# A new order inside a written-out chunk, and other buffers for a gated recurrence, in a fused two-layer kernel

## The chip, the cores and the metric

One core of one Trainium2 chip runs the whole program in one launch. The metric is the device time of that launch in microseconds (us), median of the runs. In the profile PE is TensorE (PEld its weight loads), DVE is VectorE, ACT is ScalarE, POOL is GpSimd and SP the engine that issues the transfers. A tag such as L1188 is a line of the kernel's source, before the change.

## The reference, cut to what matters

Two layers act on 2 x 1024 tokens of 128 features. The first one's sequence mixer takes the first half of the launch and is not touched here. What the change touches is the first layer's memory lookup and the whole second layer:

```python
# layer 0, memory: 8 heads, 2 x 32 keys, the best 8 of each side, the best 8 of the pairs
s, i = top_k(sim, 8)                        # sim from batch-normed tokens and keys
scores, pk = top_k(all pair sums, 8); idx = i_x * 32 + i_y at pk
o = gelu(inputs @ key_in[idx]) * softmax(scores);  y = sum over o * key_out[idx]
# layer 1, gated recurrence (on x concatenated with 16 position features)
dx = x @ W_dx + b_dx;  xh = sqrt(1 - sigmoid(a_logit)**2) * (x @ W_x + b_x)
gate_x, gate_a = sigmoid(xh @ W_gx + b_gx), sigmoid(xh @ W_ga + b_ga)
a = gate_a * sigmoid(a_logit)
h_t = a_t * h_(t-1) + sqrt(1 - a_t**2) * (gate_x * xh)_t
attn = (dx + h @ W_o + b_o) / 2
# layer 1, experts: 4 of the 8 can be chosen, the best 2 weighted, hidden width 704
out = sum over experts of weight_e * (silu(x @ w1_e) * (x @ w3_e)) @ w2_e
```

## The kernel before, in words

After the first layer's mixer, `memory_and_second_layer` works through the 2048 tokens in 4 chunks of 512. Chunk j does, for its own tokens, the end of the memory lookup (a scatter by one-hot matrices), the second layer's norm, its recurrence and its experts; in between it does the beginning of the lookup for the next chunk n = j + 1 (choice of the best pairs, the one-hot matrices) and, near its end, the first search for chunk n2 = j + 2. A prologue does these steps for the first chunks.

Every engine has its own list of instructions, written out by hand in the order in which it runs them, and the lists wait for each other by semaphores. In PE, ACT and DVE a loop `Fori` runs the chunk twice (j = 0, 1) and two written-out copies follow; in POOL and SP the loop runs three times and one copy follows.

The steps that matter here, in the order of a chunk:

- DVE `totals_and_cells`: 16 sums `total` (L1123) of the scatter's two parts, each after an ACT eviction (L946) and each followed by a POOL product (L919). Between the sums it puts `numbers` (L1075, L1076), four blocks of `cells` (L1086) and four of `best` (L1098) of chunk n. Then `places` (L1107) and `choose`.
- PE `mixed` (L1419), DVE `normed` (the norm of layer 1), PE's transposes, `dense` (L1388, memory scores for chunk n, evicted by ACT with Gelu), the product for xh (L1466, L1467), the routing logits (L1469), the products for dx (L1476, L1477) and the two gate products (L1480).
- ACT turns the gate products into `gx` and `ga` (Sigmoid, L995), squares `ga` into `root` (L997) and takes the square root (L999). ACT loads a function table (ACT_TABLE_LOAD) where the function changes its set.
- DVE `select` (L1143 to L1164) finds the chosen cells of chunk n; PE `turn` (L1395, L1398) transposes them; DVE `one_hots` (L1170 to L1199) makes the one-hot matrices from them: `cone` and `rone` by comparison (L1188), `cw` by a product (L1199). DVE `recur` (L1229 to L1244) does the logits, the gated input and the scan of the recurrence; it stands before `one_hots`.
- The experts: PE `hidden` (L1428) makes 22 tiles in two passes of 11; ACT evicts each with Silu and Copy (L969, L970), POOL multiplies the two (L911). PE `outputs` (L1445, L1447) follows each pass. ACT's Exp of the routing logits (L1002) and `weights` (L957, L959) stand after the first three tiles, and so does PE's `turn`.
- DVE `gate` (L1249 to L1281) makes the routing weights, `add_up` (L1288) sums the experts, `find` (L1062, L1069) searches for chunk n2 what PE `similar` (L1381) made, `finish` (L1297) closes the chunk. PE's last product of a chunk is h times W_o (L1503).

`xh`, `gx`, `ga` and `root` lie in four tiles of the experts' buffer `hid` (the 8th to the 11th), so ACT's 8th Silu waits for the scan (`h_ok`).

Of the kernel before, what the change touches and what calls it, by code (L numbers as in the profile page):

```python
# [11 lines left out]
ALU = mybir.AluOpType  # L12
# [3 lines left out]
P = 128  # L16
# [705 lines left out]
TG = CH // P  # L722
# [24 lines left out]
LRU_TILE = TILES - 4  # L747
# [3 lines left out]
LINKS = 19  # L751


def memory_and_second_layer(nc, io, t, m):
# [5 lines left out]
    with ExitStack() as ctx:  # L760
# [75 lines left out]
        xh, gx, ga, root = (hid[:, LRU_TILE + k] for k in range(4))  # L836
# [24 lines left out]
        lg_mm, lg_ok, exp_ok = sem("lg_mm"), sem("lg_ok"), sem("exp_ok")  # L861
        xh_mm, xh_ok, gate_mm, gate_ok, sq_ok, root_ok, h_ok = (
# [7 lines left out]
        with nc.Block() as block:  # L870
            @block.sync
            def _(sp):
# [20 lines left out]
                with sp.Fori(0, STEPS - 1) as j:  # L893
                    store(j)
                    load(j + 1)
                store(STEPS - 1)

            @block.gpsimd
            def _(pool):
# [21 lines left out]
                with pool.Fori(0, STEPS - 1) as j:  # L921
                    products(j)
                    hidden(j)
                products(STEPS - 1)
                hidden(STEPS - 1)

            @block.scalar
            def _(act):
# [43 lines left out]
                def chunk(j, n, n2):  # L972
# [23 lines left out]
                    act.wait_ge(gate_ok, 2 * j + 2)  # L996
# [27 lines left out]
                with act.Fori(0, STEPS - 2) as j:  # L1024
                    chunk(j, j + 1, j + 2)
                chunk(STEPS - 2, STEPS - 1, None)
                chunk(STEPS - 1, None, None)

            @block.vector
            def _(dve):  # L1030
# [60 lines left out]

                def best(x, link, after):
# [32 lines left out]
                def totals_and_cells(j, n, made):  # L1125
# [40 lines left out]
                def one_hots(n, made):  # L1166
# [11 lines left out]
                    dve.wait_ge(hi_ok, 2 * n + 2)  # L1178
                    link(nc.vector.tensor_tensor(wp[:, 1], wr[:, :, None].to_broadcast(twice), wp[:, 0], ALU.subtract))
                    after()  # L1180

                    def halves(x, cols):
                        return x.rearrange("p t (c x) -> p t c x", x=2), cols // 2

                    for dst, cols, idx, span in ((cone, 2 * CC, cb, P), (rone[:], RR, rb, RPIECE)):
                        for t0 in range(0, PAIRS * P, span):
                            out, half = halves(dst[:, t0:t0 + span], cols)
                            last = nc.vector.tensor_tensor(out, idx[:, t0:t0 + span, None, :].to_broadcast([P, span, half, 2]),  # L1188
                                                           iota_r[:, 0:cols].rearrange("p (c x) -> p c x", x=2)[:, None].to_broadcast([P, span, half, 2]),
                                                           ALU.is_equal)  # L1190
                    link(last)
# [107 lines left out]
                def chunk(j, n, n2):  # L1299
# [9 lines left out]
                    if n is not None:  # L1309
                        select(n, made)  # L1310
# [329 lines left out]
```

## Time and profile before

| what | us |
|---|---|
| median of 3 runs | 1114.64 (1114.09 to 1117.61) |
| the profiled execution | 1111.18 |
| its span, first to last instruction | 1109.3 |
| PE busy | 859.1 (77%) |
| DVE busy | 842.7 (76%) |
| ACT busy | 626.9 (57%) |
| POOL busy | 500.7 (45%) |

Times in rows count from the start of the span. The four chunks fill the span from about 625 us to its end; everything ahead of them keeps its instructions but for two or three moved ones. A busy share is a mean over stages with different limits. TensorE's granted clock (PEclk) has two levels, 1.2 and 2.4 GHz: 1.00 in a row is the upper one throughout, 0.50 the lower one.

### The profile page before, as it was taken

The page shows a single profiled execution, that of the slowest core. Times are in us where ns is not written, and L with a number is a line of the kernel's source. Part 1 is how long each engine was busy: PE and PEld are TensorE (multiplying, and loading weights), DVE is VectorE, ACT ScalarE, POOL GpSimd, SP SyncE. Part 2 cuts the span into 40 slices and gives each one's busy share as a digit, 9 for nine tenths or more (in the row PEclk, how much of TensorE's full clock was granted, in tenths as well). Part 3 has the DMA queues.
Part 4 walks back from the last instruction along what each step waited for, and adds up shares of the span by engine and source line. Part 5 has one row for each costly group of instructions (what it writes and reads, how often), then busy time and mean ns, then how long its engine had stood idle before and what let it go on. Part 6 is the DMA issues. An engine that isn't in the chain of part 4 may idle for free.

```text
span 1109.3 us, 14539 instructions
## 1 busy us (share of the span) xinstructions
PE 859.1 (77%) x4736; PEld 501.7 (45%) x4736; DVE 842.7 (76%) x2216; ACT 626.9 (57%) x1119; POOL 500.7 (45%) x298
## 2 busy tenths in 40 slices
PE   2777639889889889883431588997799888997998
PEld 2323324444444444463210453666355653675465
DVE  5676468999999999935789986997699986942201
ACT  4366779999999999942130237232644137332532
POOL 0022207998999999930000214524165215542333
PEclk9888858999999999997565598997999898998799
DMA  2133242252253241103400000000000000000000
GB/s 84 40 122 110 79 132 77 58 133 77 57 133 95 58 117 55 38 1 130 174 1 0 2 1 1 1 1 21 0 0 0 21 1 0 1 22 1 0 1 10
DMA packets 21998, 51.49 MB, mean 46 GB/s; under 512 B 3902, under 2 KB 10977, under 8 KB 21545
## 3 DMA queue, kind: packets, MB, share of 16 engines
q1 hardware_dynamic: 21929, 50.66, 15.5%
q8 instruction: 32, 0.52, 0.2%
q14 instruction: 37, 0.30, 0.1%
HBM read 39.90 MB, written 10.75 MB: 46 GB/s over the span
## 4 chain that ended last, share of the span: by engine, by line
issue 25%; PE 16%; POOL 9%; ACT 2%; DVE 1%; POOLq 0%; DVEq 0%; ACTq 0%
POOL hid L911 5%; PE hps L1428 4%; PE sps L1428 3%; POOL gg L919 3%; PE sim L1447 2%; PE yps L1447 2%; PE yps L1419 1%; PE yps L1445 1%; PE sim L1445 1%; PE sps L1410 0%; PE sim L1477 0%; PE sim L1476 0%; PE sps L1388 0%; DVE sm L1123 0%; PE hps L1480 0%
## 5 line engine op out<-in xcount | busy, mean ns | idle before, releaser
L625 POOL TENSOR_TENSOR hc<-hst,cb 128x1024 f32<-128x1024 f32 x128 | 300.0, 2373 | 52.2 <-DVE hst L587 50.8
L587 DVE TENSOR_TENSOR_SCAN hst<-dA,dbx 128x1024 f32<-128x1024 f32 x128 | 286.0, 2271 | 9.3 <-issue 5.7
L911 POOL TENSOR_TENSOR hid<-hid,h 128x512 f32<-128x512 f32 x88 | 135.9, 1554 | 218.5 <-ACT h L970 218.4
L558 ACT ACTIVATE prod<-uT,BT 128x256 f32<-128x256 f32 x442 | 188.4, 494 | 4.4 <-PE dbx L507 3.9
L507 PEld LDWEIGHTS dbx<-ident,prod 128*128 128x128 f32 x1024 | 112.7, 143 | 147.8 <-DVE hst L587 90.6
L507 PE MATMUL dbx<-ident,prod 128*128 128x128 f32 x1024 | 142.3, 283 | 41.1 <-DVE hst L587 27.1
L569 ACT ACTIVATE dA<-dtr,Au 128x1024 f32<-128x1024 f32 x128 | 145.4, 1136 | 1.5 <-DVE hst L587 1.4
L531 PE MATMUL yps<-hc,red 128*64 128x512 f32 x512 | 137.9, 618 | 3.4 <-POOL hc L625 3.4
L919 POOL TENSOR_TENSOR gg<-sm,gg 128x256 f32<-128x256 f32 x64 | 46.5, 736 | 173.0 <-DVE sm L1123 172.5
L1428 PE MATMUL hps<-x2T,w 128*128 128x512 f32 x176 | 89.7, 634 | 12.3 <-ACT hid L995 10.7
L1188 DVE TENSOR_TENSOR rone<-ecell,iota_r 128x2048 f16<-128x2048 f16 x64 | 98.7, 1614 | 0.0
L1428 PE MATMUL sps<-x2T,w 128*128 128x512 f32 x176 | 86.3, 614 | 8.4 <-ACT h L970 8.4
L969 ACT ACTIVATE hid<-sps 128x512 f32<-128x512 f32 x44 | 26.3, 598 | 83.5 <-PE sps L1428 78.2
L946 ACT ACTIVATE ev<-sps 128x256 f32<-128x256 f32 x64 | 24.4, 383 | 86.3 <-PE sps L1410 85.6
L1410 PE MATMUL sps<-cw,rone 128*128 128x32 f16 x1024 | 50.1, 216 | 26.5 <-DVE sm L1123 25.8
L190 POOL TENSOR_TENSOR u_t<-dt_t,xc 128x1024 f32<-128x1024 f32 x6 | 16.7, 2804 | 110.2 <-DVE dt_t L347 110.2
L1428 PEld LDWEIGHTS hps<-x2T,w 128*128 128x128 f32 x176 | 34.7, 201 | 60.4 <-issue 38.9
L1410 PEld LDWEIGHTS sps<-cw,rone 128*128 128x128 f16 x1024 | 44.0, 113 | 33.8 <-DVE sm L1123 31.6
L1428 PEld LDWEIGHTS sps<-x2T,w 128*128 128x128 f32 x176 | 33.7, 197 | 51.9 <-issue 32.5
L1288 DVE SCALAR_TENSOR_TENSOR xc<-yps,xw,xc 128x128 f32<-128x128 f32 x32 | 9.0, 343 | 46.4 <-PE yps L1447 46.1
L1447 PE MATMUL sim<-w,hid 128*128 128x128 f32 x320 | 44.2, 285 | 0.0
L1447 PE MATMUL yps<-w,hid 128*128 128x128 f32 x320 | 44.2, 285 | 0.0
(241 smaller groups left out, 1401.2 us busy)
## 6 DMA issues: line engine op xcount, KB each, us to landing
cb<-scr_c SPq DMA_DIRECT2D x64, 256.0 KB, 4.0
dtr<-scr_dt SPq DMA_DIRECT2D x32, 256.0 KB, 5.6
scr_xc<-xc SPq DMA_DIRECT2D x8, 512.0 KB, 3.6
scr_dt<-dt_t SPq DMA_DIRECT2D x8, 512.0 KB, 4.6
xch<-scr_xc SPq DMA_DIRECT2D x8, 512.0 KB, 4.9
w<-w_dram SPq DMA_DIRECT2D x1, 2816.0 KB
w<-w_dram SPq DMA_DIRECT2D x1, 1408.0 KB
scr_x<-x SPq DMA_DIRECT2D x2, 512.0 KB, 3.2
```

The lines of the kernel that those rows point to most:

```text
L507: last = nc.tensor.transpose(dbx[k % 2][:, n * P:(n + 1) * P], prod[:, g % NP, n, q].rearrange("t i e -> t (i e)"), t["ident"][:])
L531: last = nc.tensor.matmul(yps[q // 2][E64 * j:E64 * j + E64, cols], m["red"][:], hc[:, (k + j) % NHC, cols], start=False, stop=(p == NPAIR ...
L558: ins = nc.scalar.activation(out, u_, ACT.Copy, scale=b_)
L569: nc.scalar.activation(dA[:, k % NA], m["dtr"][:, q], ACT.Exp, scale=m["Au"][:, u, QE * p + q:QE * p + q + 1]).then_inc(dA_ok, 1)
L587: nc.vector.tensor_tensor_scan(hst[:, k % NH], dA[:, k % NA], dbx[k % 2][:], 0.0, ALU.mult, ALU.add).then_inc(scan_ok, 1)
L625: nc.gpsimd.tensor_tensor(hc[:, k % NHC], hst[:, k % NH], cb[:, g % NC_], ALU.mult).then_inc(hc_ok, 1)
L911: nc.gpsimd.tensor_tensor(h, h, h3[:, i % 2], ALU.mult).then_inc(hid_ok, 1)
L919: nc.gpsimd.tensor_tensor(g, sm[:, k % NSM], g, ALU.mult).then_inc(p_ok, 1)
L1188: last = nc.vector.tensor_tensor(out, idx[:, t0:t0 + span, None, :].to_broadcast([P, span, half, 2]), iota_r[:, 0:cols].rearrange("p (c x) ...
L1410: last = nc.tensor.matmul(sps[k % 2][:, :, :, :, s].rearrange("r w b c -> r (w b c)"), rone[:, tok], cw[:, tok].rearrange("p w c -> p (w c ...
L1428: ins = nc.tensor.matmul(hbank[i % 2][w], w13[:, w, p, k * P:(k + 1) * P], x2T[:], start=True, stop=True)
L1447: last = nc.tensor.matmul(ybank[q][:, g], hid[:, k, blk], w2[:, p, k], start=False, stop=(k == tile0 + FULL - 1))
```

## The change

All engines' loops over the chunks are now written out, four copies each. `xh` and `root` lie in the buffer `ev` of the scatter's evictions, `gx` and `ga` in the buffer `sm` of its sums. On DVE `numbers` and `cells` of a chunk come one chunk earlier, after the last `find`; `recur` is cut into `logits`, `gated` and the rest, and `one_hots` into `indices`, `columns`, `rows` and `weighted`, and the parts are put in another order. On ACT the square, the root and the Exp come between the two passes of the experts, and a new semaphore `gx_ok` keeps the square (which overwrites `xh`) behind the gated input. On PE the gate products and the rest of `dense` come ahead of the logits and dx, and `turn` ahead of the experts.

```diff
-LRU_TILE = TILES - 4
+NUMBER_LINKS = 2
...
-        xh, gx, ga, root = (hid[:, LRU_TILE + k] for k in range(4))
+        xh = root = ev[:].rearrange("r a b c s -> r (a b c s)")
+        gx, ga = (sm[:, 2 * k:2 * k + 2].rearrange("r a b c s -> r (a b c s)") for k in range(2))
...
-                with pool.Fori(0, STEPS - 1) as j:
+                for j in range(STEPS):
                     products(j)
                     hidden(j)
-                products(STEPS - 1)
-                hidden(STEPS - 1)
...
@@ scalar: hidden
                         act.wait_ge(h1_mm, HT * j + i + 1)
-                        if i == LRU_TILE:
-                            act.wait_ge(h_ok, j + 1)
...
@@ scalar: chunk, after the two sigmoids
-                    act.wait_ge(gate_ok, 2 * j + 2)
+                    hidden(j, 0, EARLY)
+                    if n is not None:
+                        weights(n)
+                    hidden(j, EARLY, TILES)
+                    act.wait_ge(lg_ok, j + 1)
+                    nc.scalar.activation(w8[:, :, 0:XE], w8[:, :, 0:XE], ACT.Exp).then_inc(exp_ok, 1)
+                    act.wait_ge(gx_ok, j + 1)
                     nc.scalar.activation(root, ga, ACT.Square, scale=a_col[:, 0:1]).then_inc(sq_ok, 1)
                     act.wait_ge(sq_ok, j + 1)
                     nc.scalar.activation(root, root, ACT.Sqrt, scale=-1.0, bias=1.0).then_inc(root_ok, 1)
-                    hidden(j, 0, EARLY)
-                    act.wait_ge(lg_ok, j + 1)
-                    nc.scalar.activation(w8[:, :, 0:XE], w8[:, :, 0:XE], ACT.Exp).then_inc(exp_ok, 1)
-                    if n is not None:
-                        weights(n)
-                    hidden(j, EARLY, HT)
+                    hidden(j, TILES, HT)
                     act.wait_ge(hid_ok, HT * (j + 1))
...
@@ vector
+                def all_cells(n):
+
+                    link, after = links(n, step_ok, PER, [0])
+                    numbers(n, link)
+                    for x in range(len(CELL_BLOCKS)):
+                        cells(x, link, after)
...
                     for k in range(SB):
                         total(j, k)
-                        if k == 1:
-                            numbers(n, link)
-                        elif 2 <= k < 2 + len(CELL_BLOCKS):
-                            cells(k - 2, link, after)
-                        elif 2 + len(CELL_BLOCKS) <= k < 2 + len(CELL_BLOCKS) + TG:
-                            best(k - 2 - len(CELL_BLOCKS), link, after)
+                        if 2 <= k < 2 + TG:
+                            best(k - 2, link, after)
...
+                def gated(j):
+
+                    dve.wait_ge(gate_ok, 2 * j + 2)
+                    nc.vector.tensor_tensor(gx, gx, xh, ALU.mult).then_inc(gx_ok, 1)
...
@@ vector: chunk
-                    made, made2 = [0], [0]
+                    made, made2 = [NUMBER_LINKS], [0]
...
                     if n is not None:
                         select(n, made)
+                    logits(j, link, after)
+                    if n is not None:
+                        indices(n, made)
+                        columns(n, made)
+                    gated(j)
+                    if n is not None:
+                        rows(0, PAIRS * P)
+                        weighted(n, made)
                     recur(j, link, after)
-                    if n is not None:
-                        one_hots(n, made)
                     gate(j, link, after)
                     add_up(j, 0)
                     add_up(j, 1)
...
                     add_up(j, 2)
                     if n2 is not None:
                         find(n2, 3)
+                        all_cells(n2)
                     add_up(j, 3)
                     finish(j)
...
@@ tensor: chunk, after the product for xh
-                    for g in range(TG):
-                        last = nc.tensor.matmul(sim[1][:, g * XE:(g + 1) * XE], x2T[:, g * P:(g + 1) * P], gwT[:], start=True, stop=True)
-                    last.then_inc(lg_mm, 1)
                     if n is not None:
                         dense(n, GI + 1, GI + 2)
-                    for g in range(TG):
-...
-                        nc.tensor.matmul(out, pe_T[:, blk], wdx2[:], start=False, stop=False, skip_group_check=True)
                     pe.wait_ge(xh_ok, j + 1)
                     for k, bank in enumerate((hps[1][:], yps[:].rearrange("p n d -> p (n d)"))):
                         nc.tensor.matmul(bank, wg[:, k], xh, start=True, stop=True).then_inc(gate_mm, 1)
                     if n is not None:
                         dense(n, GI + 2, CC)
+                    for g in range(TG):
+                        last = nc.tensor.matmul(sim[1][:, g * XE:(g + 1) * XE], x2T[:, g * P:(g + 1) * P], gwT[:], start=True, stop=True)
+                    last.then_inc(lg_mm, 1)
+                    for g in range(TG):
+...
+                    if n is not None:
                         pe.wait_ge(g_ok, CC * n + CC)
+                        turn(n)
                     pe.wait_ge(gate_ok, 2 * j + 2)
                     hidden(j, 0, EARLY)
-                    if n is not None:
-                        turn(n)
                     hidden(j, EARLY, TILES)
```

## Rows read from the trace of the kernel before

**Rows 1.** Stretch, length; busy PE, PEld, DVE, ACT, POOL (x instructions); PEclk; DMA.

```profile
670.00:696.00 26.00, 23.75 (x51) 10.12 (x52) 21.15 (x19) 18.38 (x30) 16.23 (x9) 0.87 0.00 1
```

**Rows 2.** DVE in order of time: first sums of chunks 0, 1, 3; start, length.

```profile
625.41 0.73 DVE L1123 TENSOR_TENSOR sm<-sps,ev 128x256 f32<-128x256 f32 x2
...
750.70 0.76 DVE L1123 TENSOR_TENSOR sm<-sps,ev 128x256 f32<-128x256 f32 x2 [2.38 <-issue]
...
993.09 0.83 DVE L1123 TENSOR_TENSOR sm<-sps,ev 128x256 f32<-128x256 f32 x2
```

**Rows 3.** DVE: numbers and cells in the prologue; last sums of chunks 1, 3.

```profile
553.25 0.29 DVE L1075 TENSOR_SCALAR i<-i 128x256 f32<-128x256 uint32 x1
...
555.47 0.28 DVE L1086 TENSOR_TENSOR ecell<-i,i 128x128 f16<-128x128 f32 x1
...
766.24 0.42 DVE L1123 TENSOR_TENSOR sm<-sps,ev 128x256 f32<-128x256 f32 x1 [0.39 <-ACT ev L946]
...
884.58 0.73 DVE L1098 MAX8 sc<-cand 128x8 f32<-128x20 f32 x8
...
1004.12 0.89 DVE L1123 TENSOR_TENSOR sm<-sps,ev 128x256 f32<-128x256 f32 x2 [0.68 <-ACT ev L946]
```

**Rows 4.** PE in order of time, chunk 0: start, length, idle before.

```profile
657.18 1.06 PE L1469 MATMUL sim<-gwT,x2T 128*128 128x4 f32 x8
...
670.08 3.07 PE L1428 MATMUL hps<-x2T,w 128*128 128x512 f32 x4 [3.27 <-ACT hid L995]
...
677.03 0.38 PE L1395 MATMUL trps<-ident,wp 128*128 128x128 f32 x2
...
683.23 2.57 PE L1428 MATMUL sps<-x2T,w 128*128 128x512 f32 x4 [2.16 <-ACT h L970]
...
695.42 0.48 PE L1445 MATMUL yps<-w,hid 64*128 64x128 f32 x2
...
728.89 1.88 PE L1381 MATMUL hps<-weff,xb 128*128 128x512 f32 x4
...
745.28 1.06 PE L1503 MATMUL sim<-wo,hT 128*128 128x128 f32 x8
```

**Rows 5.** ACT in order of time, chunk 0.

```profile
678.34 1.28 ACT L1002 ACT_TABLE_LOAD   x1
...
711.06 0.60 ACT L969 ACTIVATE hid<-sps 128x512 f32<-128x512 f32 x1 [13.84 <-PE sps L1428]
```

**Rows 6.** DVE in order of time, chunk 0.

```profile
664.89 0.17 DVE L1229 TENSOR_REDUCE z_col<-sim 128x4 f32<-128x16 f32 x1
...
670.06 0.69 DVE L1234 TENSOR_TENSOR hid<-hid 128x512 f32<-128x512 f32 x1 [4.70 <-ACT hid L995]
...
673.81 1.22 DVE L1244 TENSOR_TENSOR_SCAN hT<-hid 128x512 f32<-128x512 f32 x1
...
718.72 0.17 DVE L1249 TENSOR_REDUCE z_col<-w 128x4 f32<-128x32 f32 x1
...
731.84 0.13 DVE L1053 COPY mark<-off 128x1 f32<-128x1 f32 x1
...
736.30 0.14 DVE L1053 COPY mark<-off 128x1 f32<-128x1 f32 x1
```

**Rows 7.** DVE's one-hot work: prologue (584, 602 us) and chunk 0 (683 us).

```profile
584.43 18.25 DVE L1188 TENSOR_TENSOR rone<-ecell,iota_r 128x2048 f16<-128x2048 f16 x16
602.71 4.90 DVE L1199 TENSOR_TENSOR cw<-cw,wp 128x1024 f16<-128x1024 f16 x8
...
683.82 15.52 DVE L1188 TENSOR_TENSOR rone<-ecell,iota_r 128x2048 f16<-128x2048 f16 x7
```

**Rows 8.** POOL in order of time, chunk 0: first and second pass of the experts.

```profile
689.83 10.64 POOL L911 TENSOR_TENSOR hid<-hid,h 128x512 f32<-128x512 f32 x5 [0.39 <-ACT h L970]
...
723.38 1.30 POOL L911 TENSOR_TENSOR hid<-hid,h 128x512 f32<-128x512 f32 x1 [0.45 <-ACT h L970]
```

**Rows 9.** Busy time by engine in a stretch of chunk 3; columns as in group 1.

```profile
1024.00:1032.00 8.00, 8.00 (x22) 5.17 (x22) 0.41 (x3) 0.71 (x1) 0.00 (x0) 0.50 0.00 0
```

More of the change, by code:

```diff
@@ L861, in memory_and_second_layer @@
         lg_mm, lg_ok, exp_ok = sem("lg_mm"), sem("lg_ok"), sem("exp_ok")
+        gx_ok = sem("gx_ok")
         xh_mm, xh_ok, gate_mm, gate_ok, sq_ok, root_ok, h_ok = (
@@ L891, in store @@
                     sp.wait_ge(out_ok, 16 * (j + 1))
-                with sp.Fori(0, STEPS - 1) as j:
+                for j in range(STEPS):
                     store(j)
-                    load(j + 1)
-                store(STEPS - 1)
+                    if j + 1 < STEPS:
+                        load(j + 1)
             @block.gpsimd
@@ L919, in products @@
                         nc.gpsimd.tensor_tensor(g, sm[:, k % NSM], g, ALU.mult).then_inc(p_ok, 1)
-                with pool.Fori(0, STEPS - 1) as j:
+                for j in range(STEPS):
                     products(j)
                     hidden(j)
-                products(STEPS - 1)
-                hidden(STEPS - 1)
             @block.scalar
@@ L1023, in _ @@
                 normed(1)
[L1024 to L1027, printed above, removed]
+                for j in range(STEPS):
+                    chunk(j, j + 1 if j + 1 < STEPS else None, j + 2 if j + 2 < STEPS else None)
             @block.vector
@@ L1164, in select, with indices @@
                     nc.vector.tensor_reduce(esel, eq[:, :, 0:NCELL // 2], AX.X, ALU.add).then_inc(eqr_ok, 1)
-                def one_hots(n, made):
+                def indices(n, made):
                     link, after = links(n, step_ok, PER, made)
@@ L1177, in one_hots @@
                     link(nc.vector.tensor_scalar(cb, ci[:, :, None].to_broadcast(twice), off[:], None, ALU.add))
-                    dve.wait_ge(hi_ok, 2 * n + 2)
[L1179 to L1190, printed above, removed]
@@ L1191, in one_hots, with halves, one_hot @@
-                    link(last)
+                    after()
+                def halves(x, cols):
+                    return x.rearrange("p t (c x) -> p t c x", x=2), cols // 2
+                def one_hot(dst, cols, idx, t0, t1):
+                    out, half = halves(dst[:, t0:t1], cols)
+                    return nc.vector.tensor_tensor(out, idx[:, t0:t1, None, :].to_broadcast([P, t1 - t0, half, 2]),
+                                                   iota_r[:, 0:cols].rearrange("p (c x) -> p c x", x=2)[:, None].to_broadcast([P, t1 - t0, half, 2]),
+                                                   ALU.is_equal)
@@ new lines, in columns, with rows, weighted @@
+                def columns(n, made):
+                    link, after = links(n, step_ok, PER, made)
+                    for t0 in range(0, PAIRS * P, P):
+                        last = one_hot(cone, 2 * CC, cb, t0, t0 + P)
+                    link(last)
+                def rows(first, last):
+                    for t0 in range(first, last, RPIECE):
+                        one_hot(rone[:], RR, rb, t0, t0 + RPIECE)
+                def weighted(n, made):
+                    link, after = links(n, step_ok, PER, made)
+                    dve.wait_ge(hi_ok, 2 * n + 2)
+                    link(nc.vector.tensor_tensor(wp[:, 1], wr[:, :, None].to_broadcast([P, PAIRS * P, 2]), wp[:, 0], ALU.subtract))
@@ L1223, in normed, with logits @@
                                                 ALU.subtract, ALU.mult).then_inc(x2_ok, 1)
-                def recur(j, link, after):
+                def logits(j, link, after):
                     dve.wait_ge(lg_mm, j + 1)
@@ L1363, in _ @@
                 select(0, first)
-                one_hots(0, first)
+                indices(0, first)
+                columns(0, first)
+                rows(0, PAIRS * P)
+                weighted(0, first)
                 PER.append(first[0])
@@ L1367, in _ @@
                     find(1, g)
-                with dve.Fori(0, STEPS - 2) as j:
-                    chunk(j, j + 1, j + 2)
-                chunk(STEPS - 2, STEPS - 1, None)
-                chunk(STEPS - 1, None, None)
+                all_cells(1)
+                for j in range(STEPS):
+                    chunk(j, j + 1 if j + 1 < STEPS else None, j + 2 if j + 2 < STEPS else None)
             @block.tensor
@@ L1523, in _ @@
                     similar(1, g)
-                with pe.Fori(0, STEPS - 2) as j:
-                    chunk(j, j + 1, j + 2)
-                chunk(STEPS - 2, STEPS - 1, None)
-                chunk(STEPS - 1, None, None)
+                for j in range(STEPS):
+                    chunk(j, j + 1 if j + 1 < STEPS else None, j + 2 if j + 2 < STEPS else None)
 def position_rows():
```

13 lines of the change are left out of this document (7 added, 6 removed).

## The prediction

> **What bounds the kernel now.** I read the chain of waits first, to see where the chunks lie, then DVE's list in order of time, since its first sum marks the start of a chunk: 625.41, 750.70 and 993.09 us for chunks 0, 1 and 3 [rows 2]. Chunk 0 thus takes 125.3 us, of which the last 2.38 are an idle time of DVE that nothing releases, at the place where the loop goes back [rows 2]. Then busy times by stretch: in the experts' first pass of chunk 0, PE is busy for 23.75 of 26.00 us and DVE for 21.15, so neither alone sets the pace; POOL's 16.23 lie beside both [rows 1]. Then each engine's list, for the waits inside a chunk:
>
> - PE has no gap from the logits (657.18) up to 666.81, waits 3.27 for ACT's sigmoids, begins the experts at 670.08, and loses 2.16 more at 683.23, where ACT loads tables for Exp and again for Silu and runs `weights`. The first `outputs` begin at 695.42 [rows 4, 5].
> - DVE ends `select` at 664.9, waits 4.70 for the same sigmoids, runs the recurrence, and gets to `rone` only at 683.82 [rows 6, 7]. From there on it is late for the rest of the chunk: the searches begin at 727.4 (one 4.46 before 731.84), although PE needs nothing more from DVE until its own end at 746.3 [rows 4, 6].
> - The `rone` comparisons take 1.14 each alone (18.25 by 16) but 2.22 beside POOL's products (15.52 by 7), and POOL's products 2.13 (10.64 by 5) in place of 1.30 [rows 7, 8]. This slowing is mutual, and it sets the pace of the first pass.
>
> At the end of chunk 0 DVE closes at 748.3 (750.70 less the 2.38), PE at 746.3: DVE trails by 2.0 [rows 2, 4]. In chunks 2 and 3, which search for nothing, PE's list decides the end.
>
> **The change, part by part.** The sum is made against the profiled execution, 1111.18 us (span 1109.3, so 1.9 around it). The median of the runs shown is 3.5 higher.
>
> *Cells one chunk earlier.* In the prologue `numbers` and `cells` cost 2.5 us alone (553.25 to 555.75) [rows 3]. For chunk 1 they now stand ahead of the first sum of chunk 0, with nothing to hide them: **+2.5** once. For chunks 2 and 3 they stand at the end of chunks 0 and 1, counted below.
>
> *Sums without cells.* Chunk 1's sums take 16.0 us (750.70 to 766.66) with numbers, cells and bests between them; chunk 3's, with nothing between, 11.9 (993.09 to 1005.01) [rows 2, 3]. Four bests of 0.73 stay, which costs nothing if ACT's evictions hide them and 2.9 if not [rows 3]: 11.9 to 14.8, the middle being 13.4. `mixed` waits for POOL's last product and moves along. **-2.6** in each of chunks 0 to 2, -7.8 (ends -3.6 and -12.3).
>
> *Experts begin earlier.* From 657.18 PE does the same products as before in another order, 9.63 us of work to 666.81, plus `turn`, at most two transposed pairs of 0.38 [rows 4]: the experts can begin at 667.6 in place of 670.1. Their other wait is for the sigmoids. The gate products and the last of `dense` now come before logits and dx, so ACT's table load (1.28, as the one at 678.34 [rows 5]) and its two sigmoids run while PE does logits, dx and `turn`; if that cover failed, the 3.27 would come back. `turn` also waits for `select`, which ended at 664.9 [rows 6], ahead of the 666.8 at which PE comes to it: 1.9 to spare, and both move by the same 2.6. **-2.5** in each of chunks 0 to 2, -7.5 (ends 0 and -9).
>
> *First pass of the experts.* Before, 25.3 us from 670.08 to 695.42 [rows 4]. Gone are the square's and the root's table loads ahead of the first Silu and those for Exp and back. What sets the pace now is POOL beside `rone`, which comes so early that all tiles meet DVE's half-precision work. I take DVE's 2.22 per tile [rows 7]: the first tile reaches POOL some 3.0 after the start (1.9 of matmul, 1.1 of ACT), the eleventh 22.2 later, and before, `outputs` began 2.9 ahead of POOL's last tile (700.47 less 2.13 is 698.3) [rows 8]. That is 22.3, **-3.0** per chunk, -9.0. Ends: no gain if POOL gets slower than that, and 19.7 (11 tiles at the second pass's 1.79, ten from 711.06 to 728.89 [rows 4, 5]), -5.6 per chunk.
>
> *Square, root and Exp between the passes.* ACT idles 13.84 there [rows 5]. Three table loads of 1.28 and three short operations of 0.2 to 0.7 make 5.4: nothing, with 8 to spare. The new wait for `gx_ok` has the root and the second pass's evictions queued behind it on ACT, but the gated input is done on DVE some 20 us earlier. The scan waits for the root and comes after `rone`: later still.
>
> *DVE's chain.* `turn` at 666.8; before, 6.8 us lay between `turn` (677.03) and `rone` (683.82) [rows 4, 7], plus the gated input, 0.69: `rone` at 674.3, less 2.6 is 671.7. POOL's first pass lasts until 691.6, for nine comparisons at 2.22; seven follow at 1.14: 699.7. The products for `cw` fall into POOL's pause, 4.90 as in the prologue [rows 7], with the remainder of the weights 5.6: 705.3. Rest of the recurrence at most 4.3 (670.06 to 675.03 less 0.69), gate and two sums 8.7 (718.72 to 727.4), first search 4.46 [rows 6]: 722.8. PE has the second search's input ready at 665.0 + 22.3 + 34.4 (before: 695.42 to 729.8 [rows 4]) = 721.7. The two are even, so neither gives the other's gain away.
>
> *End of chunks 0 and 1.* From there PE needs 16.5 (729.8 to 746.3). DVE needs three searches, 13.4, the cells, 2.5, and sums with the finish, 3.1 (736.30 to 748.3 less two searches) [rows 2, 6]: 19.0. It trails by 2.5 in place of 2.0: **+0.5** each, +1.0 (ends 0 and +5).
>
> *Loops written out.* The 2.38 at the way back goes [rows 2]: **-2.4**. Chunk 2, a first copy of its code already before, is what the new copies look like. SP's transfers keep their order and the store is followed by 20 us in which nobody needs the load.
>
> *Chunk 3.* No `dense`, no one-hots: PE's work up to the experts keeps its length. Only the stall for Exp inside the first pass goes, of which chunk 0 shows 2.16 with `weights` in it [rows 4]: **-1.3** (ends 0 and -2.2).
>
> *Buffers.* Nothing: the 8th Silu's wait for the scan was over long before (scan at 675.0 [rows 6]), and `ev` and `sm` are free once `mixed` has begun.
>
> Sum: +2.5 - 7.8 - 7.5 - 9.0 + 1.0 - 2.4 - 1.3 = **-24.5**. The profiled execution would take 1086.7, the median 1090.
>
> **The rivals.** *POOL and DVE alternate strictly.* If the two never overlap at all, a tile costs 1.30 + 1.14 = 2.44 [rows 7, 8]: the first pass 24.5, a gain of 0.8 in place of 3.0, and DVE's chain gets later by about 3, one more than PE, at the end of chunks 0 and 1. That gives back 6.6 + 2: 1099. For it: now all eleven tiles meet DVE. Against it: five tiles in 10.64 are already what an overlap of such tiles costs, and it is less. The Trainium skill, page "SBUF — State Buffer", section "Who interferes with whom", calls the port pair of VectorE and GpSimd an exclusive lock, which a VectorE `tensor_tensor` with both inputs in SBUF also contends for. By that rule the sum would be this rival's 1099; the trace's 2.13 to 2.22 agrees with the lock's direction, not with all of its size.
>
> *Nothing gained.* DVE was the one that was late, and if its chain kept its length (`rone` at 2.22 for all 16, 17 longer than alone [rows 7]; cells no longer hidden) only chunk 2 and the loop would gain, while the cells cost: about 1111 to 1117. Against it: the pause of 13.84 between POOL's passes [rows 5] is now certain to hold the tail of this work.
>
> *Slower: the lower clock.* In chunk 3 TensorE stands at the lower level while busy for 8.00 of 8.00 us [rows 9], so work alone did not lift it there at once. If the new order, with `turn` waiting for DVE, let the clock fall to it between xh and the experts, the 10.4 us of PE work there would take twice as long: +31 over three chunks, 1121. It decides only if all three chunks fall; with two the result is still 1111. Against it: the gap of 3.27 ahead of the experts, after which the first tile took 3.07 [rows 4], is what goes.
>
> *More than forecast.* Bests wholly hidden and the experts at PE's pace where PE decides: 1077 to 1083.
>
> **How the numbers follow.** A difference under 0.3% (3.3 us) can't be told from none. Chances: the forecast 0.56 (its own range 1083 to 1096), strict alternation 0.20, more than forecast 0.11, nothing gained 0.06, the lower clock 0.07. The range takes in the first three: 1079 to 1104. Faster 0.87, same 0.06, slower 0.07.
>
> **What would show it.** DVE's sums of chunks 0 to 2 span 13 to 14 us. PE has no idle time over 1 us ahead of the experts. The first pass takes 22 to 23 us, and POOL's tiles in it 2.1 to 2.2. ACT's square, root and Exp lie in its pause. DVE's `rone` begins about 12 us earlier in the chunk. Chunks 0 and 1 take about 115 us, chunk 2 about 110. I am wrong if PE waits for `select` at `turn`, if POOL's tiles take over 2.4, or if DVE closes chunks 0 and 1 more than 5 us behind PE.

## The result, and the profile after

| | before | after |
|---|---|---|
| median of 5 runs, us | 1115.05 (1114.09 to 1117.61) | 1105.84 (1102.23 to 1107.07) |
| the profiled execution, its span | 1111.18, 1109.3 | 1106.26, 1104.3 |

The change makes the kernel faster, by a ratio of 0.9903 (95% interval 0.9879 to 0.9927): 9.2 us of the 24.5 that were forecast. The time lies 2 us above the forecast's range, 1079 to 1104.

DVE's first sums mark the chunks, as in [rows 2]; columns are start, length, instruction, idle time ahead of it.

```profile
628.34 0.74 DVE L1127 TENSOR_TENSOR sm<-sps,ev 128x256 f32<-128x256 f32 x2
...
749.52 0.74 DVE L1127 TENSOR_TENSOR sm<-sps,ev 128x256 f32<-128x256 f32 x2
...
872.23 0.74 DVE L1127 TENSOR_TENSOR sm<-sps,ev 128x256 f32<-128x256 f32 x2
...
988.38 0.83 DVE L1127 TENSOR_TENSOR sm<-sps,ev 128x256 f32<-128x256 f32 x2
```

Set against the starts of before (625.41, 750.70, 874.80 and 993.09, end at 1109.3), this is where the 5.0 us between the two profiled spans come from, in us:

| | start | chunk 0 | chunk 1 | chunk 2 | chunk 3 | sum |
|---|---|---|---|---|---|---|
| length before | | 125.3 | 124.1 | 118.3 | 116.2 | |
| length after | | 121.2 | 122.7 | 116.2 | 115.9 | |
| measured | +2.9 | -4.1 | -1.4 | -2.1 | -0.3 | -5.0 |
| forecast | +2.5 | -10.0 | -7.6 | -8.1 | -1.3 | -24.5 |

So about 6 us are missing in each of chunks 0 to 2. They are not missing on PE. Its list in chunk 0, to be held against [rows 4]:

```profile
667.42 1.88 PE L1459 MATMUL hps<-x2T,w 128*128 128x512 f32 x4
...
687.67 0.48 PE L1476 MATMUL yps<-w,hid 64*128 64x128 f32 x2
...
725.13 0.46 PE L1476 MATMUL yps<-w,hid 64*128 64x128 f32 x2 [2.11 <-DVE xc L1310]
...
741.23 1.06 PE L1534 MATMUL sim<-wo,hT 128*128 128x128 f32 x8
749.99 3.80 PE L1441 MATMUL sps<-cw,rone 128*128 128x32 f16 x64 [6.76 <-DVE sm L1127]
```

The experts begin without a wait 39.1 us into the chunk (before 44.7), the first pass takes 20.25 (before 25.3, forecast 22.3), and the first `outputs` begin 59.3 into the chunk (before 70.0). In the three chunks PE gained 28.3 up to there, 4 more than its forecast. Then come waits for DVE: 2.11 ahead of the second `outputs`, where before had none, and 6.76 in the next scatter, where before had 3.91. DVE's list shows why:

```profile
667.62 0.42 DVE L1170 CAST cw<-trps 128x256 uint32<-128x256 f32 x1 [1.90 <-PE trps L1429]
...
669.46 3.43 DVE L1186 TENSOR_TENSOR cw<-ecell,iota_r 128x2048 f16<-128x2048 f16 x2
672.82 1.75 DVE L1251 TENSOR_TENSOR sm<-sm,ev 128x512 f32<-128x512 f32 x1
674.50 27.89 DVE L1186 TENSOR_TENSOR rone<-ecell,iota_r 128x2048 f16<-128x2048 f16 x16
...
703.03 9.28 DVE L1214 TENSOR_TENSOR cw<-cw,wp 128x1024 f16<-128x1024 f16 x8
712.23 1.26 DVE L1255 TENSOR_TENSOR carry<-hT,follows 128x1 f32<-128x1 f32 x1
...
715.78 2.25 DVE L1266 TENSOR_TENSOR_SCAN hT<-sm,ev 128x512 f32<-128x512 f32 x1
...
726.18 0.15 DVE L1050 COPY mark<-off 128x1 f32<-128x1 f32 x1
```

and POOL's the reason:

```profile
672.22 21.15 POOL L913 TENSOR_TENSOR hid<-hid,h 128x512 f32<-128x512 f32 x10 [0.41 <-ACT h L968]
704.48 3.25 POOL L913 TENSOR_TENSOR hid<-hid,h 128x512 f32<-128x512 f32 x2 [11.11 <-ACT h L968]
```

POOL's pause is the 11.11 us before 704.48. `rone` fills nearly all of it, and of the products (703.03 to 712.2) only the first 1.4 us lie in it. The rest, and the scan behind it, run beside the second pass. The kernel before had this too: there POOL's pause ended at 712.23, and the products took 8.13.

```profile
712.23 1.46 POOL L911 TENSOR_TENSOR hid<-hid,h 128x512 f32<-128x512 f32 x1 [11.76 <-ACT h L970]
710.66 8.13 DVE L1199 TENSOR_TENSOR cw<-cw,wp 128x1024 f16<-128x1024 f16 x8
```

The first search, due 92.9 into the chunk by the forecast's chain, begins at 97.8, and DVE closes the chunk at 749.5, 7.2 behind PE's last product.

Chunk 2 searches for nothing. There PE itself waits for DVE ahead of the second `outputs`, longer than in chunks 0 and 1:

```profile
970.51 0.76 PE L1476 MATMUL yps<-w,hid 64*128 64x128 f32 x2 [4.59 <-DVE xc L1310]
```

A second thing is new. `mixed`, at the upper clock 7.41 long in each chunk of before, takes 1.6 longer in chunks 1 to 3. PE after, chunks 0 and 1:

```profile
642.55 7.41 PE L1450 MATMUL yps<-ko,gg 128*128 128x128 f32 x64 [1.78 <-POOL gg L921]
...
763.70 8.98 PE L1450 MATMUL yps<-ko,gg 128*128 128x128 f32 x64 [1.82 <-POOL gg L921]
```

and the stretches around it in chunk 1, first of the kernel after, then of the kernel before (columns as in [rows 1]; the third column from the end is the granted clock):

```profile
758.00:763.00 5.00, 3.21 (x85) 2.62 (x81) 2.82 (x12) 2.98 (x7) 4.52 (x8) 1.00 0.01 3
763.00:770.00 7.00, 6.30 (x42) 6.31 (x43) 5.52 (x64) 1.97 (x3) 0.64 (x1) 0.76 0.00 0
770.00:776.00 6.00, 5.38 (x31) 3.60 (x30) 2.88 (x15) 1.30 (x3) 0.00 (x0) 1.00 0.01 1
```

```profile
759.00:767.00 8.00, 6.31 (x124) 5.36 (x121) 5.98 (x43) 3.06 (x8) 6.44 (x10) 0.75 0.00 0
767.00:775.00 8.00, 7.47 (x65) 7.44 (x66) 5.42 (x64) 1.70 (x2) 0.47 (x1) 1.00 0.00 1
```

The scatter's last groups now run at 2.4 GHz with PE busy 3.21 of 5.00 us, and the 1.2 GHz that before lay in the scatter, where PE had time, falls into `mixed`, for which DVE waits.

### The profile page after: what moved, and what is told of

Same layout as the page of the kernel before. It is cut to its first block, busy times and chain, and to the rows that moved or that the text cites. A ratio compares the mean times of both kernels' runs of the same rounds, so it can differ in the third digit from the quotient of the medians.

```text
span 1104.3 us, 14049 instructions
## 1 busy us (share of the span) xinstructions
PE 856.5 (78%) x4736; PEld 503.0 (46%) x4736; DVE 848.4 (77%) x2216; ACT 625.9 (57%) x1118; POOL 505.5 (46%) x298
## 4 chain that ended last, share of the span: by engine, by line
DVE 30%; PE 19%; ACT 2%; issue 1%; POOL 1%; DMA 0%; SPq 0%; DVEq 0%
DVE rone L1186 9%; DVE i L1066 4%; PE yps L1450 3%; DVE cw L1214 3%; DVE s L1059 2%; PE hps L1459 2%; PE sps L1459 2%; PE sps L1419 2%; PE yps L1478 2%; PE sim L1478 1%; PE sps L1441 1%; DVE sm L1127 1%; DVE cw L1186 1%; DVE xc L1310 1%; ACT ev L946 1%
## 5 line engine op out<-in xcount | busy, mean ns | idle before, releaser
L913 POOL TENSOR_TENSOR hid<-hid,h 128x512 f32<-128x512 f32 x88 | 141.6, 1621 | 191.6 <-ACT h L968 190.7
L1186 DVE TENSOR_TENSOR rone<-ecell,iota_r 128x2048 f16<-128x2048 f16 x64 | 101.9, 1665 | 0.0
L1459 PE MATMUL hps<-x2T,w 128*128 128x512 f32 x176 | 85.2, 607 | 0.8 <-ACT h L968 0.7
L1459 PE MATMUL sps<-x2T,w 128*128 128x512 f32 x176 | 83.9, 600 | 0.7 <-ACT h L968 0.7
L1441 PE MATMUL sps<-cw,rone 128*128 128x32 f16 x1024 | 43.6, 204 | 34.4 <-DVE sm L1127 34.1
L1441 PEld LDWEIGHTS sps<-cw,rone 128*128 128x128 f16 x1024 | 38.2, 105 | 41.0 <-DVE sm L1127 38.5
L967 ACT ACTIVATE hid<-hps 128x512 f32<-128x512 f32 x44 | 26.3, 599 | 43.6 <-PE hps L1459 33.5
L1478 PE MATMUL yps<-w,hid 128*128 128x128 f32 x320 | 48.2, 302 | 0.0
```

The source lines that it names most:

```text
L913: nc.gpsimd.tensor_tensor(h, h, h3[:, i % 2], ALU.mult).then_inc(hid_ok, 1)
L967: nc.scalar.activation(hid[:, i % TILES], hbank[i % 2][0], ACT.Silu)
L1186: return nc.vector.tensor_tensor(out, idx[:, t0:t1, None, :].to_broadcast([P, t1 - t0, half, 2]), iota_r[:, 0:cols].rearrange("p (c x) -> ...
L1441: last = nc.tensor.matmul(sps[k % 2][:, :, :, :, s].rearrange("r w b c -> r (w b c)"), rone[:, tok], cw[:, tok].rearrange("p w c -> p (w c ...
L1459: ins = nc.tensor.matmul(hbank[i % 2][w], w13[:, w, p, k * P:(k + 1) * P], x2T[:], start=True, stop=True)
L1478: last = nc.tensor.matmul(ybank[q][:, g], hid[:, k, blk], w2[:, p, k], start=False, stop=(k == tile0 + FULL - 1))
```

## The experiments

Four theories. **A**: DVE's chain is the bound of chunks 0 to 2, and what was put beside POOL's second pass (products, recurrence) took the gain. **B**: the lower clock at `mixed` took it. **C**: the written-out loops cost something. **D**: the move of root and scan is what the change does gain by. All ratios are to the kernel before. Differences between two experiments are of medians; each ratio is known to some 3 us, so a difference under some 4 tells little. By the ratios three differences to the changed kernel that follow, 11.4, 8.6 and 18.0, are 9.3, 6.2 and 13.8.

**POOL's second pass made short.** The multiplication in the second pass is left out but for one of 512 columns; its instructions and semaphores stay.

```diff
-                        h = hid[:, i % TILES]
-                        nc.gpsimd.tensor_tensor(h, h, h3[:, i % 2], ALU.mult).then_inc(hid_ok, 1)
+                        cols = CH if i < TILES else 1
+                        h = hid[:, i % TILES, 0:cols]
+                        nc.gpsimd.tensor_tensor(h, h, h3[:, i % 2, 0:cols], ALU.mult).then_inc(hid_ok, 1)
```

> The changed kernel, but POOL multiplies only the first of the 512 columns in the 11 tiles of the experts' second pass (the other columns of those tiles stay unmultiplied). Theory A (DVE's chain is the bound: the products for cw and the rest of the recurrence fell into POOL's second pass and are slowed there): products 9.3 -> 4.9, recurrence 5.7 -> 2.9, gate 8.2 -> 5.9 us, so DVE closes chunks 0 and 1 some 8 earlier each, and chunk 2's wait of PE (4.6 and the slow stretch behind it) goes: about 1083 to 1087. Rival B (the lower clock of TensorE around the scatter and mixed eats the gain): PE's length unchanged, at most 3 faster than the changed kernel's 1106. Rival C (written-out loops cost): no move from 1106.

Measured: 1084.24, ratio 0.9718 (0.9688 to 0.9747). DVE in chunk 0:

```profile
705.27 4.90 DVE L1215 TENSOR_TENSOR cw<-cw,wp 128x1024 f16<-128x1024 f16 x8
...
711.67 1.22 DVE L1267 TENSOR_TENSOR_SCAN hT<-sm,ev 128x512 f32<-128x512 f32 x1
...
726.71 0.15 DVE L1051 COPY mark<-off 128x1 f32<-128x1 f32 x1 [3.69 <-PE hps L1413]
```

With POOL out of the way the products take the 4.90 of the forecast, the scan 1.22, and ahead of the second search DVE waits 3.69 for PE. A holds. The 21.6 us to the changed kernel are an upper bound for what the collisions cost, since PE too no longer waits for POOL's tiles.

**The loops alone.** The kernel before with all its loops written out, nothing else (PE's shown; the other engines' likewise).

```diff
-                with pe.Fori(0, STEPS - 2) as j:
-                    chunk(j, j + 1, j + 2)
-                chunk(STEPS - 2, STEPS - 1, None)
-                chunk(STEPS - 1, None, None)
+                for j in range(STEPS):
+                    chunk(j, j + 1 if j + 1 < STEPS else None, j + 2 if j + 2 < STEPS else None)
```

> The kernel before with nothing changed but the loops written out. Theory A: the idle 2.4 at the way back goes, 1112 to 1113, no other difference. Rival B: the same. Rival C (written-out loops cost time, by fetching or by where they change the pace): 1115 to 1120, with unexplained gaps in the new copy of chunk 1.

Measured: 1112.9, ratio 0.9971 (0.9955 to 0.9987), 3.2 us of gain by the ratio. The forecast's -2.4 lies in the interval; C falls.

**The recurrence later.** The changed kernel with `recur` behind the first two sums of experts.

```diff
-                    recur(j, link, after)
                     gate(j, link, after)
                     add_up(j, 0)
                     add_up(j, 1)
+                    recur(j, link, after)
```

> The changed kernel with the rest of the recurrence moved behind the first two sums of the experts (it is needed only by PE's last product). Theory A: PE's waits for the first sum (2.1, 2.1, 4.6) go, chunk 2 gains 5 to 7, and in chunks 0 and 1 the recurrence meets less of POOL's second pass, some 2 each: 1095 to 1098. Rival B: up to 2 faster. Rival C: no move.

Measured: 1096.6, ratio 0.9841 (0.9813 to 0.9868). PE no longer waits ahead of its second `outputs`. In chunk 0 `mixed` and the first two tiles of the experts ran at the lower clock (the tiles 3.62 and 2.50 in place of 1.88 each). That put POOL's second pass later, 81.0 into the chunk in place of 76.1, and the products, 77.3 into it, met the pause:

```profile
706.44 4.90 DVE L1214 TENSOR_TENSOR cw<-cw,wp 128x1024 f16<-128x1024 f16 x8
```

In chunks 1 and 2 they took 8.13 and 8.14. What a DVE instruction costs here depends on where POOL's pause lies at that moment.

**More products.** Four of the eight products for `cw` are done a second time in each chunk, the same values twice.

```diff
...
+                        last = nc.vector.tensor_tensor(out, one, w, ALU.mult)
+                    link(last)
+                    after()
+                    for t0 in range(0, PAIRS * P, WPIECE):
```

> The changed kernel with 4 of the 8 products for cw done twice (same values). Theory A: each of the 4 costs about 1.15 beside POOL and all of it shows at the end of chunks 0, 1 and 2: 4.6 each and 2.4 once in the prologue, some +14 to +17: about 1120 to 1123. Rivals B and C (DVE not the bound): only the prologue's 2.4 and little more, 1108 to 1111.

Measured: 1118.6, ratio 1.0066 (1.003 to 1.0101), 12.8 more than the changed kernel; below A's numbers by 1.4, with runs from 1116.2 to 1129.2, and far from B's. Most of the added work shows in the time: it is on the path that sets the end.

**Root and scan back.** The move of root and scan alone undone: ACT's two instructions ahead of the first Silu again, the gated input ahead of `indices`, the scan ahead of `rows`.

```diff
                     logits(j, link, after)
+                    gated(j)
...
                         columns(n, made)
-                    gated(j)
+                    recur(j, link, after)
                     if n is not None:
                         rows(0, PAIRS * P)
                         weighted(n, made)
-                    recur(j, link, after)
```

> The changed kernel with the move of root and scan alone undone: ACT squares and takes the root ahead of the first Silu again, and DVE does the gated input and the scan ahead of the comparisons for `rone`; all else stays. Theory A (DVE's chain is the bound; the scan cost 5.7 us beside POOL's second pass): the scan ahead of the comparisons costs DVE about 1 to 1.5 less, but `rone` begins some 4 us later and ACT's two table loads hold the first Silu back by about 3, so the products end 3 later against a pause that moves by 3 too: 1102 to 1110, no more than 4 us to either side of 1105.8. Rival D (the move of root and scan is what the change gains by): the 9 us are gone, 1112 to 1118.

Measured: 1094.42, ratio 0.982 (0.9795 to 0.9846). D falls, and A's number is missed on the other side: the move of root and scan costs 11.4 us, though not by A alone, as the chunks show below. DVE in chunk 0, same rows as of the changed kernel:

```profile
668.43 0.69 DVE L1251 TENSOR_TENSOR sm<-sm,ev 128x512 f32<-128x512 f32 x1 [0.50 <-ACT sm L993]
...
672.75 2.36 DVE L1186 TENSOR_TENSOR cw<-ecell,iota_r 128x2048 f16<-128x2048 f16 x2
675.03 0.15 DVE L1255 TENSOR_TENSOR carry<-hT,follows 128x1 f32<-128x1 f32 x1
...
677.59 1.23 DVE L1266 TENSOR_TENSOR_SCAN hT<-sm,ev 128x512 f32<-128x512 f32 x1
678.73 28.89 DVE L1186 TENSOR_TENSOR rone<-ecell,iota_r 128x2048 f16<-128x2048 f16 x16
...
708.25 7.05 DVE L1214 TENSOR_TENSOR cw<-cw,wp 128x1024 f16<-128x1024 f16 x8
...
722.83 0.15 DVE L1050 COPY mark<-off 128x1 f32<-128x1 f32 x1
```

The chunk starts at 628.94. The gated input takes 0.69 in place of 1.75 (it stands where DVE waited for `turn` anyway), the two comparisons for `cone` 2.36 in place of 3.43, the rest of the recurrence 3.7 in place of 5.7, the products 7.05 in place of 9.28, since POOL's second pass begins only at 710.85, 81.9 into the chunk in place of 76.1. Most of that delay is the lower clock, at `mixed` and at the first two tiles of the experts (3.62 and 2.40). `rone` begins 49.8 into the chunk, 3.6 later than in the changed kernel (1.6 of this is `mixed`, which ran at the lower clock in this chunk 0), and takes 1.0 longer. The first search comes 93.9 into the chunk, 3.9 sooner. PE's first `outputs` begin 5.8 later (694.05), and PE ends 2.1 later in the chunk, at 745.0, but still 2.5 ahead of DVE, 747.45. Chunk by chunk the profiled execution, at 1090.0 below the median, is 2.7, 7.1, 6.4 and 0.8 shorter than the changed kernel's; in chunks 1 and 2, 1.6 each of that is `mixed` at the upper clock.

**Cells in the wait for `mixed`.** The kernel with the later recurrence, and `numbers`, `cells` and `best` behind the last sum.

```diff
                         total(j, k)
-                        if 2 <= k < 2 + TG:
-                            best(k - 2, link, after)
+                    numbers(n, link)
+                    for x in range(len(CELL_BLOCKS)):
+                        cells(x, link, after)
+                    for x in range(TG):
+                        best(x, link, after)
                     places(link, after)
...
```

> The kernel of e3 (the rest of the recurrence behind the first two sums of experts), with `numbers`, `cells` and `best` put behind the last of the 16 sums, where DVE waits 4.1 us for `mixed`; nothing of them is left in the prologue, at the end of a chunk or between the sums. Theory A: the end of chunks 0 and 1 gets 2.5 shorter, where DVE closes 2.2 behind PE, and the 2.5 ahead of chunk 0 go; the sums take 11.9 in place of 13.2, and what DVE does behind them, 5.4 longer, ends about 1.3 behind `mixed`, so no more is gained there: 1087 to 1091. If the end of a chunk is PE's and not DVE's, only the 2.5 of the prologue go: 1093 to 1095.

Measured: 1092.43, ratio 0.981 (0.9792 to 0.9829): 4.2 below the kernel with the later recurrence, 1.4 above A's range and 0.6 below that of the other theory, by which PE ends the chunks: it does not decide between them. The sums of chunk 0 still took 13.1, not 11.9, although nothing stood between them.

**Idle work for TensorE.** The changed kernel with products of two `ident` tiles in the scatter, into a bank that nobody reads then.

```diff
                         last.then_inc(s_mm, 1)
+                        if k >= 2:
+                            busy(1 if k < SB - 1 else 14)
...
+                        nc.tensor.matmul(hps[1][:, 0:P], t["ident"][:], t["ident"][:], start=True, stop=True)
```

> The changed kernel with idle work added on TensorE that nobody reads: one product of 128x128 float32 behind each of the groups 2 to 14 of the scatter, and 14 behind the last, where TensorE waits for POOL ahead of `mixed`. Theory B (the clock falls because TensorE is idle in the scatter and ahead of `mixed`): `mixed` takes 7.4 in place of 9.0 in chunks 1 to 3 and the sums keep their pace: 1100 to 1103. If the clock at `mixed` does not follow from that idle time, `mixed` stays at 9.0 and the time at 1105 to 1107; if the added work holds the scatter back, 1108 and more.

Measured: 1107.17, ratio 0.9942 (0.9921 to 0.9963). `mixed` was at the upper clock in all chunks, but the 14 products took 3.4 us and held it back: inconclusive. With fewer:

```diff
-                        if k >= 2:
-                            busy(1 if k < SB - 1 else 14)
+                        if k >= SB // 2:
+                            busy(1 if k < SB - 1 else 6)
```

> As e7 with less idle work, since in e7 the 14 products ahead of `mixed` took 3.4 us where POOL leaves 1.8: one product behind each of the groups 8 to 14 of the scatter and 6 behind the last. Theory B (the lower clock at `mixed` is a cost of 1.6 in each of chunks 1 to 3): `mixed` 7.4 in all four chunks, the scatter's pace as in the changed kernel: 1100 to 1103. If DVE would be as late without it, or if the clock falls all the same: 1104 to 1107.

Measured: 1097.26, ratio 0.9847 (0.9819 to 0.9874), 8.6 below the changed kernel, more than B had said. The stretches of chunk 1 again, PE now busy 5.00 of 5.00 us ahead of `mixed`:

```profile
758.00:763.00 5.00, 5.00 (x124) 4.81 (x120) 2.65 (x7) 2.30 (x6) 4.62 (x7) 1.00 0.01 3
763.00:770.00 7.00, 6.69 (x74) 6.48 (x71) 6.24 (x69) 2.05 (x3) 2.47 (x4) 1.00 0.00 0
770.00:776.00 6.00, 5.66 (x34) 3.87 (x32) 3.08 (x16) 2.25 (x4) 0.00 (x0) 1.00 0.02 4
```

Chunk by chunk (starts at 630.11, 751.40, 869.15 and 983.34, end at 1095.4): chunk 0, whose `mixed` ran at the upper clock in both kernels, is as long as without the idle work, 121.3 against 121.2. Chunk 2 is 2.0 shorter, 1.6 of it `mixed`. Chunk 3 is 3.9 shorter: 1.6 by `mixed`, and 2.7 by the logits and dx behind it (7.3 to 4.7), which now run at 2.4 GHz for the most part, less some that is lost again. Chunk 1 is 5.0 shorter, of which `mixed` explains 1.6; the rest is that DVE's products met the pause (4.91 in place of 9.28). So B is real, some 7 us by the clock itself in this execution (1.6 in three chunks, and 2.7); another 3 are A's. Against both stands a chunk 0 that begins 1.8 later. That the idle work holds the clock at `mixed` shows in every profile: in the four kernels with it, none of 16 `mixed` fell; in the ten without, the kernel before and the changed one among them, 22 of 40 did.

The Trainium skill, "TensorE: Matmul & The Clock Gate", section "A second HAM failure mode: psum-queue depth-cycling", tells of a bf16 kernel in which TensorE idles briefly between groups of matmuls, swings between its two levels and loses throughput by it. The scatter agrees in direction: PE idle for about a third of the stretch ahead of `mixed`, and `mixed` 7.41 or 9.0.

**Both.** Root and scan back, and the smaller idle work.

> e5 and e9 together: root and scan back ahead of the first Silu, and the smaller idle work for TensorE in the scatter. If theories A and B name two separate costs, e9's gain stays: in e5 `mixed` ran at the lower clock in chunks 0 and 3 (1.6 each), and the products ahead of the experts in chunk 3 took 2.6 more than in e9, 5.8 together: 1087 to 1091, where the prediction had forecast the changed kernel. If the chunks' end becomes PE's with e5 alone, or the clock's cost is taken up by the wait of DVE: 1093 to 1096.

Measured: 1087.86, ratio 0.9779 (0.9749 to 0.9808). It is the fastest of the kernels that compute everything, and the two costs add up within what the runs can tell: 11.4 and 8.6 of them make 20.0, measured 18.0. With the clock at `mixed` held up in both, the move of root and scan costs 9.4 (1097.26 against 1087.86). The expectation was met in part by luck: the 2.6 that it counted for the products ahead of the experts in chunk 3 did not come, logits and dx took 7.33 there, as in the changed kernel. `mixed` is at the upper clock in all four chunks:

```profile
643.85 7.41 PE L1457 MATMUL yps<-ko,gg 128*128 128x128 f32 x64 [0.32 <-POOL gg L921]
...
984.35 7.41 PE L1457 MATMUL yps<-ko,gg 128*128 128x128 f32 x64 [0.31 <-POOL gg L921]
```

**Root and scan back, cells in the wait.**

> e5 (root and scan back ahead of the first Silu) with `numbers`, `cells` and `best` put behind the last sum as in e6. Theory A: e6 gained 4.2 over e3 by this, and DVE closes chunks 0 and 1 of e5 about 2.5 behind PE as well: 1088 to 1092. If PE ends the chunks once root and scan are back: only the 2.5 of the prologue, 1092 to 1094.

Measured: 1099.84, ratio 0.9872 (0.9846 to 0.9899): 5.4 slower than without the cells' move, a miss. With 5.4 us more behind the sums it is DVE and no longer `mixed` that comes last, so PE waits for the norm, and the clock falls behind that wait. PE in chunk 1:

```profile
757.85 7.41 PE L1451 MATMUL yps<-ko,gg 128*128 128x128 f32 x64 [2.00 <-POOL gg L921]
...
771.75 1.10 PE L1492 MATMUL sim<-ident,hid 128*128 128x128 f32 x4 [3.91 <-DVE hid L1240]
773.06 2.06 PE L1420 MATMUL sps<-xnT,kinT 128*128 128x512 f32 x2 [0.21 <-ACT gg L938]
```

The two products at 773.06 take 1.12 at the upper clock. That wait is not all of the loss: the products for `cw` took 10.28 in chunk 1 (8.12 without the cells' move), and in chunk 2 `mixed` too was at the lower clock, 9.04 in place of 7.41. This kernel and the one with cells and idle work together show that the gains of single edits do not simply add:

> e6 and e7 together: recurrence behind the first two sums of experts, numbers, cells and bests behind the last sum, and idle work for TensorE in the scatter. If `mixed` no longer decides once DVE has 5.4 us more to do behind the sums, the clock is worth nothing here and it equals e6, 1087 to 1091; if `mixed` still ends last, up to 4.8 less, 1083 to 1086.

Measured: 1098.73, ratio 0.986 (0.9839 to 0.9881), 6.3 slower than the cells' move alone; that it would equal it was wrong. The larger idle work holds `mixed` back here too: it begins 16.3 into chunk 0 in place of 13.9.

**Cells back.** The changed kernel with `numbers`, `cells` and `best` between the sums again, nothing of them ahead of chunk 0 or at a chunk's end.

> The changed kernel with `numbers`, `cells` and `best` back between the sums, as before the change; nothing of them is left ahead of chunk 0 or at the end of chunks 0 and 1; all else stays. By the terms of the prediction the sums get 2.6 longer in three chunks, and 2.5 ahead of chunk 0 and 0.5 at the end of two chunks go, since the end of the chunk would be PE's: 4.3 slower, 1109 to 1111. Theory A (DVE's chain sets the end of chunks 0 and 1 whole): the 2.5 at the end of both go in full, so 7.8 is set against 7.5: no difference, 1104 to 1108.

Measured: 1105.8, ratio 0.9923 (0.9899 to 0.9948), no difference to the changed kernel, as A said. The prediction's terms for this part were worth 4.3 us of gain; they are worth nothing while DVE ends the chunk, since the same 2.5 us stand on its list at either place.

## Why the prediction was wrong, step by step

- *Cells ahead of chunk 0*, +2.5: measured +2.9. Right.
- *Sums without cells*, -2.6 each: the sums take 13.2 (forecast 13.4). But `mixed` behind them came to the lower clock, 1.6 each in chunks 1 to 3, so that DVE's norm came only 2.5, 1.2 and 0.7 us sooner in the chunk. A lower clock was named as a rival, at another place and at a price of 31; this small one was not priced. The faster sums are not its reason. With the cells back the sums are as slow as before, and `mixed` still took 8.86, 8.87 and 9.04 in the same three chunks, of which the first is shown here; with the loops alone it took 9.04 in chunk 1.

```profile
763.60 8.86 PE L1452 MATMUL yps<-ko,gg 128*128 128x128 f32 x64 [1.73 <-POOL gg L921]
```

- *Experts earlier, first pass shorter*: right in direction, and more than forecast. PE doesn't wait ahead of the experts, POOL's tiles take 2.1, the pass 20.25 and not 22.3, below the 22 to 23 named as a sign. *Strict alternation*, at 24.5, is refuted by that.
- *Square, root and Exp between the passes*: ACT does them from 690.14, in its idle time. Right for ACT; what it means for DVE is the next point.
- *DVE's chain*: the failed step. It begins where forecast (`rone` 46.2 into the chunk, forecast 46.3; its end 74.0, forecast 74.3). Then "The products for `cw` fall into POOL's pause, 4.90" is wrong: 9.28, 9.28 and 10.27. The pause of 13.84 was read from the kernel before [rows 5], and it is ACT's; POOL's was 11.76. The first pass that the same prediction makes shorter ends the pause sooner as well: it lies 65.0 to 76.1 into the chunk, and the products begin at 74.7. Nothing in the sum compared these two. By the prediction's own numbers the first `outputs` begin at 687.3, and POOL's second pass came 16.8 behind them before (695.42 to 712.23): the pause would have ended at 704.1, ahead of the products' end, 705.3, and of the whole recurrence. The faster first pass moved it 2 us more. Behind them the rest of the recurrence takes 5.7 in place of "at most 4.3", as scan and small products slow down beside POOL. Together +5.8 on DVE in chunk 0, with the gate 0.5 shorter than forecast: this is the 5 us by which the search begins too late. "The two are even, so neither gives the other's gain away" fell by this alone.
- *Root and scan* were counted as pure gain: fewer table loads ahead of the experts. The kernels with both put back show that the move costs 11.4 us, or 9.4 with the clock at `mixed` held up. In the kernel before, the recurrence was done before DVE's wait for `turn`, so it held up nothing; at its new place all of it lies on the chain that sets the end, and beside POOL.
- *End of chunks*, +0.5: DVE closes 7.2 behind PE, and the prediction had named this (more than 5) as a sign of being wrong. Its own sum was short here as well: by its 722.8 for DVE and 721.7 for PE, which it called even, DVE trails by 3.6 and not by 2.5, which makes +1.6 a chunk.
- *Loops*, -2.4: right. *Chunk 3*, -1.3: measured -0.3; its `mixed` at the lower clock took 1.6.

"Nothing gained", the rival in which DVE's chain keeps its length, named the right engine and was given 0.06, though the chain did get some 4 us shorter up to the first search (97.8, before 102.0); its counter-argument was the pause. The measured 1105.84 lies between it and the forecast.

The Trainium skill, "SBUF — State Buffer", section "Who interferes with whom", has a VectorE instruction with two inputs in SBUF contend with a GpSimd one that reads SBUF. The traces agree beyond what the prediction used it for: the scan takes 1.22 or 2.25, the gated input 0.69 or 1.75. By that rule the recurrence had to be priced at its new place as well, not only `rone`.

What stays open: why the clock falls at `mixed` in some chunks of a kernel and not in others (not in chunk 0 of the changed kernel, nor in chunks 1 and 2 of the one with root and scan back). That idle work in the scatter holds it up is shown; which chunk it falls in without, and what in the change made it more frequent, is not.

## What to carry to other kernels

When work is to hide in another engine's pause, work out where the pause begins and ends in the new schedule, not in the old one: the edits that bring the work forward move the pause too. A step taken off one engine's path must be priced at its new place on every engine that it issues to, beside what runs there. And after a gain on the engine that waited, look at once for the one that is late next; here PE gained 28 us up to the first `outputs`, and most of it was given back, by DVE above all.

## What the runs showed of the hardware

- A DVE instruction with two SBUF inputs that met a POOL product mostly took about 1.05 us more, whatever its size: the 128x1 product 0.15 or 1.26, the gated input 0.69 or 1.75, the scan 1.22 or 2.25, a comparison 1.14 or 2.2. Not each one meets a product: of the recurrence's five, three did in chunk 0 of the changed kernel and one with root and scan back, 5.7 and 3.7 us. One input is no protection: the cast into `ecell` took 0.43, and 1.37 beside a POOL product in the kernel before.
- Idle work on TensorE was worth 8.6 us to the changed kernel: 13 products in each scatter kept `mixed` at 7.41 in place of 9.0. More of it, 14 products where there was time for 6, gave the gain back.
